# Attention and mixture of experts on one core: the first maximum chunk of a step ahead of the gate products on VectorE

## The chip, the core and the metric

The program runs on one core of a Trainium2 chip. The metric is the device time of one execution in microseconds (us), as the median of several runs. The core has five engines that matter here: TensorE (PE, with its weight loads shown apart as PEld), VectorE (DVE), ScalarE (ACT), GpSimd (POOL) and SyncE (SP, which only issues transfers). Each engine works through its own instructions in the order in which they are written; between engines only semaphores hold one back.

## What is computed

Sixteen batch items of 256 rows and 128 channels go through one transformer layer. Cut to what matters:

```python
x = x + attention(layernorm(x))      # 16 heads of 8 channels, relative positions
x = x + experts(layernorm(x))        # 8 experts, each row goes to the one with the largest logit

attn = q @ k.T * scale + rel         # rel: q times an embedding of the clipped distance
attn = softmax(attn, axis=-1)        # over 256 keys, with the row maximum subtracted
out  = (attn @ v) @ Wo.T + bo

xs = x * (sigmoid(top_logit) * mask_of_expert)
out = out + (xs @ w_up.T) * silu(xs @ w_gate.T) @ w_down.T
```

## The kernel before

One batch item passes through a pipeline of several loop steps; a step works on different parts of six items at once. The loop (`run`, L305) has 13 steps, i = 2 to 14, written out without a branch. What comes before fills the pipeline, what comes after drains it. In step i the engines' lists (`step_all`, one for each engine: L924 for PE, L1380 for ACT, L1921 for DVE, L2230 for POOL) treat:

- i+1 (`i1`): the scores for the row maxima. They are made in 16 chunks, n = 0 to 15, of all 16 heads by 32 queries by 128 keys. `max_chunk` (L576) on PE writes chunk n into the PSUM bank MX0 or MX1, by n's parity; `maxima` (L1747, the instruction at L1756) on DVE takes the maximum of each row of the bank into MXR. Chunk n may overwrite its bank when the maxima of chunk n-2 are taken: PE waits for the semaphore `s_tr`. DVE waits for `s_mx_full`.
- i (`i0`): the scores again, for the softmax: `score_chunk` on PE into the banks SC0 and SC1, `exps` (L1131) on ACT out of them into PT.
- i-1 (`m1`): values times probabilities (`pv`, L710), its turning and division by the row sum on DVE (`out_turn` to `out_back`, the last at L1739, which leaves OC), the cut of OC into two 16-bit halves on POOL (`attention`, at L2105 and L2107), and the output projection (`project_out`) on PE into the bank BB.
- i-2 (`m2`): the experts. `gate_up` on PE leaves gate and up products in the bank BA, `gates_scale` on ACT (L1288) moves them to GUF, `gate_tanh` on ACT (L1367) makes GE = tanh of half the gate. Then the two **gate products** on DVE: `hidden_gate` (L1688, the instruction at L1693) makes GS = (GE + 1) * gate, and `hidden_product` (L1696, the instruction at L1703) makes HF = 0.5 * GS * up. POOL cuts HF into H16 (`hidden`, again at L2105 and L2107); PE turns it (`h_turn`, L752, into BB), ACT copies it out (`turned_h`, HT, L1212), DVE masks it (HM, L1789), PE multiplies with the down weights in the next step (`down_half`).

POOL's list in a step is: the cut of OC, the cut of HF, the cut of the query and key projections of i+2 (`qk`, 640 columns), then the two layernorm scales, the rest of the cuts and sums. What SP writes to memory of the queries and keys waits for the third of these cuts.

Nothing plans the order: it is the order of the calls in the four `step_all`. Around the place of the change PE's list is

```python
gate_up(m2, 0); gate_up(m2, 1)
project_qk(i2)
max_chunk(i1, 0); max_chunk(i1, 1)
score_chunk(i0, 0)
down_half(m3, 0)
score_chunk(i0, 1)
max_chunk(i1, 2)        # waits for maxima(i1, 0)
project_out(m1)
```

In the first step there is no i-3, so `down_half` is left out; in the last there is no i+2, so `project_qk` is left out, and ACT's `qk` too.

The text says "chunk n" for a chunk of `max_chunk`, and "maxima n" for its instruction on DVE.

Of the kernel before, what the change touches and what calls it, by code (L numbers as in the profile page):

```python
# [103 lines left out]
def build(nc, x, w_all, small, b_rows, dist_t, key_rest, ident16, ident32, sel, sel4, wide_k, flat_q, turned_q,  # L104
          out):
    with ExitStack() as ctx:
# [1398 lines left out]
        def _(dve):  # L1505
            v = nc.vector

            def ln1_stats(bt):
                if not bt.there():
                    return  # L1510
                if (due := bt.by(-1).count(4, 4)) is not None:
                    dve.wait_ge(s_ln1, due)
                dve.wait_ge(s_xf[bt.par], bt.half(16, 16))
                for t in range(NT):
                    v.bn_stats(ST1[:, t, :], XF[bt.par][:, t, :]).then_inc(s_ln1, 1)

            def ln1_aggregate(bt):

                if not bt.there():
                    return  # L1520
                if (due := bt.by(-1).count(2, 2)) is not None:
                    dve.wait_ge(s_xnf, due)
                dve.wait_ge(s_ln1, bt.count(4, 2))
                apart(dve, bt)
                for t in range(NT):
                    v.bn_aggr(MV1[:, t, :], ST1[:, t, :]).then_inc(s_ln1, 1)
# [161 lines left out]
            def hidden_gate(bt):  # L1688

                if not bt.there():  # L1690
                    return
                dve.wait_ge(s_ge, bt.count(1, 1))
                v.scalar_tensor_tensor(GS[:, :, :], GE[:, :, :], 1.0, GUF[:, :, 0, :],  # L1693
                                       ALU.add, ALU.mult).then_inc(s_h, 1)

            def hidden_product(bt):  # L1696

                if not bt.there():
                    return
                dve.wait_ge(s_h, bt.count(2, 1))  # L1700
                if (due := bt.by(-1).count(2, 2)) is not None:
                    dve.wait_ge(s_h16, due)
                v.scalar_tensor_tensor(HF[:, :, :], GS[:, :, :], 0.5, GUF[:, :, 1, :],  # L1703
                                       ALU.mult, ALU.mult).then_inc(s_h, 1)

            def out_turn(bt, half):

                if not bt.there():
                    return
                if half == 0:  # L1710
                    if (due := bt.by(-1).count(3, 2)) is not None:
                        dve.wait_ge(s_on, due)
                dve.wait_ge(s_pv_full, bt.count(2, half + 1))
                v.transpose(OT[:, 2 * half:2 * half + 2, :, :].rearrange("p g b r -> p (g b r)"),
                            pv_bank(bt, half)[:, :]).then_inc(s_ot, 1)

            def out_norm(bt):

                if not bt.there():
                    return  # L1720
                dve.wait_ge(s_ot, bt.count(2, 2))
                v.reciprocal(RD[:, :, :], OT[:, :, :, C]).then_inc(s_on, 1)

            def out_scale(bt):
                if not bt.there():
                    return
                dve.wait_ge(s_on, bt.count(3, 1))
                v.tensor_tensor(ON[:, :, :, :].rearrange("p b g c -> p g b c"), OT[:, :, :, 0:C],
                                RD[:, :, :].rearrange("p g (b o) -> p g b o", o=1).to_broadcast([P, NG, 8, C]),
                                ALU.mult).then_inc(s_on, 1)  # L1730

            def out_back(bt):

                if not bt.there():
                    return
                dve.wait_ge(s_on, bt.count(3, 2))
                if (due := bt.by(-1).count(2, 2)) is not None:
                    dve.wait_ge(s_oc16, due)
                v.transpose(OC[:, :], ON[:, :, :, :].rearrange("p b g c -> p (b g c)")).then_inc(s_on, 1)  # L1739
# [7 lines left out]
            def maxima(bt, n):  # L1747

                if not bt.there():
                    return  # L1750
                lb, rt = n // 2, n % 2
                if n == 0:
                    if (due := bt.by(-1).count(1, 1)) is not None:
                        dve.wait_ge(s_mt_full, due)
                dve.wait_ge(s_mx_full, bt.count(NCH, n + 1))
                v.tensor_reduce(  # L1756
                    MXR[:, rt, :].rearrange("p (j g b) -> p g j b", j=4, b=8)[:, :, :, lb],
                    MX[n % 2][:, :].rearrange("p (h l) -> p h l", l=QR), axis=AX_X, op=ALU.max,
                    apply_transpose=True).then_inc(s_tr, 1)
# [118 lines left out]
            def max_cut(bt):  # L1878

                if not bt.there():  # L1880
                    return
                dve.wait_ge(s_mt_full, bt.count(1, 1))
                if (due := bt.by(-1).count(2, 2)) is not None:
                    dve.wait_ge(s_m16, due)
                v.tensor_reduce(MN[:, :], BA[:, 0:NT * P].rearrange("p (q l) -> p l q", q=4 * NT), axis=AX_X,
                                op=ALU.max).then_inc(s_m16, 1)

            def max_scale(bt):
                if not bt.there():
                    return  # L1890
                dve.wait_ge(s_m16, bt.count(2, 1))
                if (due := bt.by(-1).half(64, 64)) is not None:
                    dve.wait_ge(s_m[1 - bt.par], due)
                v.tensor_scalar(M16[:, :], MN[:, :], -1.0 / MSCALE, None, ALU.mult).then_inc(s_m16, 1)

            def masks(bt):
                if not bt.there():
                    return
                dve.wait_ge(s_eid, bt.count(1, 1))
                if (due := bt.by(-1).count(2, 2)) is not None:  # L1900
                    dve.wait_ge(s_xm, due)
                if (due := bt.by(-1).count(NE // 2, NE // 2)) is not None and not ends(bt):
                    dve.wait_ge(s_mh, due)
                for e in range(NE):
                    v.tensor_scalar(MK[:, e, :], EIDL if ends(bt) else EID[:, :], float(e), None, ALU.is_equal).then_inc(s_mk, 1)

            def rows_mask(bt, t):
                if not bt.there():
                    return
                if t == 0:  # L1910
                    if (due := bt.by(-1).count(1, 1)) is not None:
                        dve.wait_ge(s_gu_full, due)
                    dve.wait_ge(s_x2t, bt.count(1, 1))
                    dve.wait_ge(s_mk, bt.count(NE, NE))
                x = slice(P * t, P * t + P)
                for s in range(2):
                    last = v.tensor_tensor(XM[:, s, :, x], X2T[:, s:s + 1, x].to_broadcast([P, NE, P]),  # L1917
                                           MK[:, :, x], ALU.mult)
                last.then_inc(s_xm, 1)

            def step_all(trip, u):  # L1921
                i3, i1, i0, m1, m2 = [Batch(trip, u + k) for k in (3, 1, 0, -1, -2)]
                ln1_stats(i3)
                ln1_aggregate(i3)
                max_cut(i0)
                max_scale(i0)
                masks(m2)
                rows_mask(m2, 0)
                rows_mask(m2, 1)
                out_turn(m1, 0)  # L1930
                out_turn(m1, 1)
                out_norm(m1)
                out_scale(m1)
                out_back(m1)
                hidden_gate(m2)
                hidden_product(m2)
                maxima(i1, 0)
                maxima(i1, 1)
                maxima(i1, 2)
                attended(m1)  # L1940
                maxima(i1, 3)
                ln2_stats(m1)
                maxima(i1, 4)
                ln2_aggregate(m1)
                maxima(i1, 5)
                maxima(i1, 6)
                maxima(i1, 7)
                hidden_mask_first(m2)
                maxima(i1, 8)
                maxima(i1, 9)  # L1950
                hidden_mask_second(m2)
                maxima(i1, 10)
                maxima(i1, 11)
                maxima(i1, 12)
                logits_max(m1)
                maxima(i1, 13)
                logits_less(m1)
                maxima(i1, 14)
                logits_number(m1)
                logits_first(m1)  # L1960
                maxima(i1, 15)
# [385 lines left out]
```

## Time and profile before

| | |
|---|---|
| median of 3 runs | 427.01 us (427.0 to 427.41) |
| the profiled execution's own time | 428.49 us |
| its span, first to last instruction | 426.7 us |
| PE busy in the span | 398.3 us, 93% |
| DVE busy | 361.9 us, 85% |
| ACT busy | 296.2 us, 69% |
| POOL busy | 182.1 us, 43% |
| PE's granted clock | 0.996 of full |

The profile is of one execution. The rows below are lines of its views: a start in us from the start of the span, a duration, the engine, the line in the program, what is written and read. A number in brackets at the end of a row is the idle time of that engine just before, and who ended it.

### The profile page before, as it was taken

The page shows a single profiled execution, that of the slowest core. Times are in us where ns is not written, and L with a number is a line of the kernel's source. Part 1 is how long each engine was busy: PE and PEld are TensorE (multiplying, and loading weights), DVE is VectorE, ACT ScalarE, POOL GpSimd, SP SyncE. Part 2 cuts the span into 40 slices and gives each one's busy share as a digit, 9 for nine tenths or more (in the row PEclk, how much of TensorE's full clock was granted, in tenths as well). Part 3 has the DMA queues.
Part 4 walks back from the last instruction along what each step waited for, and adds up shares of the span by engine and source line. Part 5 has one row for each costly group of instructions (what it writes and reads, how often), then busy time and mean ns, then how long its engine had stood idle before and what let it go on. Part 6 is the DMA issues. An engine that isn't in the chain of part 4 may idle for free.

```text
span 426.7 us, 18827 instructions
## 1 busy us (share of the span) xinstructions
PE 398.3 (93%) x7840; PEld 353.3 (83%) x7840; DVE 361.9 (85%) x902; ACT 296.2 (69%) x606; POOL 182.1 (43%) x319
## 2 busy tenths in 40 slices
PE   8898898999999999999999999999999999999866
PEld 3787677798989899898989898988989898979635
DVE  4888558899898999989899989899889898898776
ACT  7655638686877778687878777786978686656221
POOL 4569516371635545453626355454536160311010
PEclk9999989999999999999999999999999999999999
DMA  7420846748392938376574929283755749000000
GB/s 266 128 77 22 225 73 201 128 148 168 121 205 58 226 69 236 76 223 109 172 157 129 199 59 241 62 228 74 220 98 184 133 134 188 10 17 14 4 13 26
DMA packets 83061, 54.62 MB, mean 128 GB/s; under 512 B 7840, under 2 KB 76832, under 8 KB 82848
## 3 DMA queue, kind: packets, MB, share of 16 engines
q1 hardware_dynamic: 81536, 53.36, 50.5%
q8 instruction: 62, 1.02, 1.1%
q10 hardware_dynamic: 1440, 0.06, 0.3%
q14 instruction: 23, 0.19, 0.2%
HBM read 31.31 MB, written 21.63 MB: 124 GB/s over the span
## 4 chain that ended last, share of the span: by engine, by line
PE 60%; ACT 19%; DVE 14%; issue 4%; POOL 2%; DMA 1%; ACTq 0%; POOLq 0%; DVEq 0%
PE MX L566 8%; ACT PT L1131 8%; PE SC L566 7%; PE PO L710 7%; PE BC L710 6%; DVE MXR L1756 6%; PE SC L572 5%; PE MX L572 5%; PE BA L544 3%; PE BA L546 3%; ACT QA L1174 3%; PE BA L545 3%; DVE GS L1693 2%; ACT X2F L1274 2%; ACT GUF L1288 2%
## 5 line engine op out<-in xcount | busy, mean ns | idle before, releaser
L1756 DVE TRANSPOSE_TENSOR_REDUCE MXR<-MX 128x16 f32<-128x512 f32 x256 | 176.7, 705 | 20.1 <-PE MX L572 13.8
L1131 ACT ACTIVATE PT<-SC 128x512 f32<-128x512 f32 x248 | 146.2, 606 | 42.1 <-PE SC L572 37.9
L566 PE MATMUL MX<-Z,K 128*128 128x128 f16 (+1 forms) x1056 | 102.1, 216 | 8.8 <-DVE MXR L1756 7.0
L566 PE MATMUL SC<-Z,K 128*128 128x128 f16 x992 | 95.8, 217 | 3.6 <-ACT PT L1131 1.5
L566 PEld LDWEIGHTS MX<-Z,K 128*128 128x128 f16 x1056 | 65.7, 97 | 14.9 <-DVE MXR L1756 13.8
L572 PE MATMUL MX<-R,TZ 128*128 128x64 f16 x1354 | 69.5, 192 | 0.0
L566 PEld LDWEIGHTS SC<-Z,K 128*128 128x128 f16 x992 | 63.4, 97 | 6.6 <-ACT PT L1131 5.9
L572 PE MATMUL SC<-R,TZ 128*128 128x64 f16 x1270 | 65.1, 192 | 0.0
L572 PEld LDWEIGHTS MX<-R,TZ 128*128 128x128 f16 x1354 | 56.6, 97 | 0.0
L572 PEld LDWEIGHTS SC<-R,TZ 128*128 128x128 f16 x1270 | 53.1, 97 | 0.0
L544 PE MATMUL BA<-W,XM 128*128 128x128 f16 x248 | 42.6, 220 | 1.1 <-DVE XM L1917 1.1
L545 PE MATMUL BA<-W,XM 128*128 128x128 f16 x248 | 42.5, 219 | 0.0
L546 PE MATMUL BA<-W,XM 128*128 128x128 f16 x248 | 42.5, 219 | 0.0
L1917 DVE TENSOR_TENSOR XM<-X2T,MK 128x1024 f16<-128x1024 f16 x64 | 40.0, 684 | 2.1
L2105 POOL TENSOR_SCALAR OC<-OC 128x256 f16<-128x256 f32 x14 | 5.7, 407 | 83.7 <-DVE OC L1739 83.7
L710 PE MATMUL PO<-PT,VS 128*32 128x256 f32 x512 | 32.9, 396 | 2.6 <-ACT PT L1131 1.8
L544 PEld LDWEIGHTS BA<-W,XM 128*128 128x128 f16 x248 | 24.2, 98 | 7.7 <-issue 7.7
L710 PE MATMUL BC<-PT,VS 128*32 128x256 f32 x480 | 29.5, 380 | 0.0
L710 PEld LDWEIGHTS PO<-PT,VS 128*32 128x32 f32 x512 | 19.0, 112 | 11.9 <-issue 6.7
L1317 ACT ACTIVATE MH<-MK 64x1024 f16<-64x1024 f16 x26 | 27.3, 1048 | 0.3
L710 PEld LDWEIGHTS BC<-PT,VS 128*32 128x32 f32 x480 | 19.6, 111 | 7.0 <-issue 0.3
L1288 ACT ACTIVATE GUF<-BA,RP 128x128 f32<-128x128 f32 x28 | 8.8, 364 | 23.9 <-PE BA L546 23.9
(295 smaller groups left out, 887.8 us busy)
## 6 DMA issues: line engine op xcount, KB each, us to landing
R<-turned_q SPq DMA_DIRECT2D x56, 256.0 KB, 5.5
turned_q<-QA SPq DMA_DIRECT2D x14, 512.0 KB, 3.5
K<-wide_k SPq DMA_DIRECT2D x14, 384.0 KB, 4.9
flat_q<-QK SPq DMA_DIRECT2D x28, 128.0 KB, 2.0
turned_q<-QA SPq DMA_DIRECT2D x14, 256.0 KB, 4.2
Z<-flat_q SPq DMA_DIRECT2D x56, 64.0 KB, 3.5
wide_k<-QK SPq DMA_DIRECT2D x14, 192.0 KB, 2.0
XF<-in_x SPq DMA_DIRECT2D x16, 128.0 KB, 4.2
```

The source lines that it names most:

```text
L544: mm(out_ap, stat(0), mov(0), start=start, stop=False, skip_group_check=True)
L545: mm(out_ap, stat(0), mov(1), start=False, stop=False, skip_group_check=True)
L546: return mm(out_ap, stat(1), mov(0), start=False, stop=stop, skip_group_check=True)
L566: last = mm(o[:, :, split:QR], keys_of, moving[:, :, split:QR], start=g == 0 and not split, stop=g == NG - 1 and not groups, skip_group_ch ...
L572: last = mm(outs[:, :, q - 8 * lb, :], TZ[:, at:at + P], rel[:, :, q, :], start=False, stop=q == groups[-1], skip_group_check=True)
L710: last = mm(pv_bank(bt, half)[32 * j:32 * j + 32, L * gg:L * gg + L], VS[bt.b % 3][:, rt, h, :], PT[:, rt, h, :], start=rt == 0, stop=rt = ...
L1131: copy(PT[:, rt, :, QR * lb:QR * lb + QR], score_bank(bt, n)[:, :].rearrange("p (h l) -> p h l", h=NH), ACT.Exp, scale=SCALE).then_inc(s_e ...
L1174: copy(QA[:, s, :, 0:L].rearrange("p a (x z) -> p a x z", z=4)[:, :, :, 0], QK16[:, s, 0:L].rearrange("p (x a) -> p a x", a=4), ACT.Copy). ...
L1288: last = copy(GUF[:, t, :, :].rearrange("p a i -> p (a i)"), BA[:, D * t:D * t + D], ACT.Copy, scale=RP1[:, t:t + 1])
L1317: copy(MH[rows, :, :], MK[rows, :, :].rearrange("p (e a) l -> p a e l", a=2)[:, a], ACT.Copy).then_inc(s_mh, 2)
L1756: v.tensor_reduce(MXR[:, rt, :].rearrange("p (j g b) -> p g j b", j=4, b=8)[:, :, :, lb], MX[n % 2][:, :].rearrange("p (h l) -> p h l", l= ...
L1917: last = v.tensor_tensor(XM[:, s, :, x], X2T[:, s:s + 1, x].to_broadcast([P, NE, P]), MK[:, :, x], ALU.mult)
```

## The change

DVE's `step_all` calls `maxima(i1, 0)` ahead of `hidden_gate(m2)` and `hidden_product(m2)`, where before it came behind them. No instruction is added or left out, on any engine, and no wait: each instruction waits for the same semaphores as before. The 13 steps change alike.

```diff
                 out_back(m1)
+                maxima(i1, 0)
                 hidden_gate(m2)
                 hidden_product(m2)
-                maxima(i1, 0)
                 maxima(i1, 1)
                 maxima(i1, 2)
                 attended(m1)
```

VectorE's list in the first loop step, around the place, as a difference of the two programs (`s_ge` is raised by ACT's tanh, `s_mx_full` by PE's chunks, `s_mt_full` by PE's turning of the previous item's maxima):

```order
 L1739 STREAM_TRANSPOSE OC<-ON 128x256 [waits s_oc16,s_on]
+L1756 TENSOR_REDUCE MXR<-MX0 128x4x4 [waits s_mx_full,s_mt_full]
 L1693 SCALAR_TENSOR_TENSOR GS<-GE,GUF 128x128 [waits s_ge]
 L1703 SCALAR_TENSOR_TENSOR HF<-GS,GUF 128x128 [waits s_h]
-L1756 TENSOR_REDUCE MXR<-MX0 128x4x4 [waits s_mx_full,s_mt_full]
 L1756 TENSOR_REDUCE MXR<-MX1 128x4x4 [waits s_mx_full]
```

The maxima of chunk 0 (MX0) now stand behind the turning of the attention output and ahead of both products; the maxima of chunk 1 (MX1) stay behind them.

TensorE's list in the first loop step, at the place where it waits for what moved; it is the same in both programs:

```order
L566 MATMUL MX0<-Z0,K40 128x128 [waits s_kl1,s_r1,s_tr,s_z1,s_v]
L572 MATMUL MX0<-R0,TZ 128x16x4 x8
L566 MATMUL MX1<-Z0,K40 128x128 [waits s_tr]
L566 MATMUL SC0<-Z2,K42 128x128 [waits s_exp,s_m0]
L572 MATMUL SC0<-R2,TZ 128x16x4 x8
L566 MATMUL SC1<-Z2,K42 128x128 [waits s_exp]
L566 MATMUL MX0<-Z0,K40 128x128 [waits s_tr]
L566 MATMUL MX0<-Z0,K40 128x128 x3
L572 MATMUL MX0<-R0,TZ 128x16x4 x8
L544 MATMUL BB<-W16,OC16 128x128 [waits s_eid,s_oc16]
```

The second MX0 group that starts with a wait for `s_tr` is chunk 2: it waits for the instruction that moved on VectorE, and nothing of TensorE's own list moved.

## Rows read from the trace of the kernel before

**Rows 1.** Busy time by engine in one step (us from:to, length, busy, clock, DMA).

```profile
177.50:200.88 23.38, 22.87 (x480) 20.94 (x477) 21.13 (x53) 18.40 (x39) 11.03 (x21) 1.00 0.63 151
```

**Rows 2.** The chain that ended last, one step: start, us, what.

```profile
176.98 0.32 ACT GE L1367
177.33 0.77 DVE GS L1693
178.33 0.72 DVE MXR L1756
...
181.75 0.42 ACT HT L1212
```

**Rows 3.** Timeline of TensorE's weight loads: chunk 2 in six of the 13 steps.

```profile
85.65 0.23 PEld L566 LDWEIGHTS MX<-Z,K 128*128 128x128 f16 x4 [0.99 <-DVE MXR L1756]
...
108.97 0.23 PEld L566 LDWEIGHTS MX<-Z,K 128*128 128x128 f16 x4 [0.35 <-DVE MXR L1756]
...
179.09 0.23 PEld L566 LDWEIGHTS MX<-Z,K 128*128 128x128 f16 x4 [0.35 <-DVE MXR L1756]
...
272.60 0.23 PEld L566 LDWEIGHTS MX<-Z,K 128*128 128x128 f16 x4
...
342.71 0.23 PEld L566 LDWEIGHTS MX<-Z,K 128*128 128x128 f16 x4 [0.35 <-DVE MXR L1756]
...
366.03 0.23 PEld L566 LDWEIGHTS MX<-Z,K 128*128 128x128 f16 x4 [1.00 <-DVE MXR L1756]
```

**Rows 4.** Timeline of TensorE, one step: end of chunk 0, chunk 4, the turning of H16.

```profile
176.94 0.40 PE L572 MATMUL MX<-R,TZ 128*128 128x64 f16 x8
...
180.81 0.39 PE L566 MATMUL MX<-Z,K 128*128 128x128 f16 x4
...
181.27 0.39 PE L742 MATMUL BB<-I,H 128*128 128x128 f16 x4
```

**Rows 5.** Timeline of VectorE, the same step.

```profile
177.33 0.76 DVE L1693 SCALAR_TENSOR_TENSOR GS<-GE,GUF 128x128 f32<-128x128 f32 x1 [0.64 <-ACT GE L1367]
178.12 0.29 DVE L1703 SCALAR_TENSOR_TENSOR HF<-GS,GUF 128x128 f32<-128x128 f32 x1
178.33 2.15 DVE L1756 TRANSPOSE_TENSOR_REDUCE MXR<-MX 128x16 f32<-128x512 f32 x3
...
183.72 1.50 DVE L1756 TRANSPOSE_TENSOR_REDUCE MXR<-MX 128x16 f32<-128x512 f32 x2 [0.51 <-PE MX L572]
```

**Rows 6.** Timeline of GpSimd, the same step: second halves of the cuts.

```profile
177.27 0.67 POOL L2107 TENSOR_TENSOR OC<-OC 128x256 f16<-128x256 f32 x1
...
178.99 0.67 POOL L2107 TENSOR_TENSOR H<-HF,H 128x256 f16<-128x256 f32 x1
...
180.44 1.40 POOL L2107 TENSOR_TENSOR QK<-QKF,QK 128x640 f16<-128x640 f32 x1
```

**Rows 7.** Timeline of VectorE: GS in the disturbed step, and in the drain.

```profile
271.14 0.46 DVE L1693 SCALAR_TENSOR_TENSOR GS<-GE,GUF 128x128 f32<-128x128 f32 x1 [0.94 <-ACT GE L1367]
...
389.72 0.26 DVE L1693 SCALAR_TENSOR_TENSOR GS<-GE,GUF 128x128 f32<-128x128 f32 x1
```

**Rows 8.** Timeline of ScalarE, typical step: the second copy of the queries, in QA.

```profile
183.82 0.78 ACT L1174 ACTIVATE QA<-QK 128x256 f16<-128x256 f16 x1
```

**Rows 9.** Timeline of the first step: TensorE's chunks 0 and 4, GpSimd's cut of OC.

```profile
83.54 0.40 PE L572 MATMUL MX<-R,TZ 128*128 128x64 f16 x8
...
83.83 0.68 POOL L2107 TENSOR_TENSOR OC<-OC 128x256 f16<-128x256 f32 x1
...
87.37 0.39 PE L566 MATMUL MX<-Z,K 128*128 128x128 f16 x4
```

**Rows 10.** Timeline of the last step: end of chunk 0, chunk 4, the cut of OC.

```profile
363.24 0.40 PE L572 MATMUL MX<-R,TZ 128*128 128x64 f16 x8
...
364.21 0.67 POOL L2107 TENSOR_TENSOR OC<-OC 128x256 f16<-128x256 f32 x1
...
367.75 0.39 PE L566 MATMUL MX<-Z,K 128*128 128x128 f16 x4
```

## The prediction, made before the changed kernel ran

> **What bounds the kernel now.** TensorE is busy for 93% of the span at full clock (table above), and one steady loop step takes 23.38 us, of which it is busy for 22.87 [rows 1]. So the views to read are those that show where TensorE waits, not who is busy most. The chain that ended last passes once in each step from ScalarE's GE to VectorE's GS and HF, from there to the maxima of chunk 0, and from these to TensorE; later it passes through the turning of H16 to ScalarE's HT [rows 2]. What the reader is to see there: the maxima of chunk 0 need nothing of GE or GS, they only stand behind them in VectorE's list. The weight loads of chunk 2 then show what this costs TensorE [rows 3]: 0.35 us idle in an ordinary step, with VectorE's maxima as releaser. I found that wait of 0.35 or 0.36 in ten of the 13 steps (first and last of the ten at 108.97 and 342.71). In the first step it is 0.99 us and in the last 1.00, since there TensorE has less to do between chunks 0 and 2. In one step, at 272.60, there is none: TensorE was some 0.3 us late there (its 272.60 against 179.09 + 4 x 23.38 = 272.61 for a step that had waited), and its own delay covered VectorE's.
>
> **What the change does to one steady step.** Chunk 0 is full when its last group ends, 176.94 + 0.40 = 177.34 [rows 4]; GS began at 177.33, on GE [rows 5]. The two things for which VectorE waits come in the same 0.02 us, so the order of the two is free to choose and no new idle time comes on VectorE: maxima 0 start at about 177.37 in place of GS. They take some 0.72 (three took 2.15 [rows 5]) and end at 178.09. Before they ended at 178.33 + 0.72 = 179.05, so they are 0.96 us earlier. TensorE is ready for chunk 2 at 179.09 - 0.35 = 178.74 [rows 3], later than 178.09 + 0.04. It therefore goes on without a wait: **0.35 us gained**, not 0.96; what is late next is TensorE's own work of score chunk 1.
>
> What is moved behind is GS and HF. GS can start at 178.01 to 178.09. How long it takes is the one unknown. In the loop it took 0.76, in the drain 0.26 for the same shape, and 0.46 in the disturbed step, where it began at 271.14 instead of 177.33 + 4 x 23.38 = 270.85 [rows 5, 7]. So its end stayed where it was, and what fixes that end is not GE: in the typical step GpSimd is in the second half of the cut of OC until 177.27 + 0.67 = 177.94 [rows 6], and GS ends 0.15 later. Behind the maxima GS starts after 177.94. I take 0.26 (nearest: a row of the same instruction with GpSimd idle), and keep 0.76 as the other end. HF (0.29) then ends at 178.60, or at 179.10, against 178.41 before: 0.19 to 0.69 later. The maxima themselves need not stretch beside GpSimd: maxima 1 ran beside the cut of HF (178.99 to 179.66 [rows 6]) and the three still took 2.15.
>
> The Trainium skill has a rule for this (SBUF — State Buffer, section "Who interferes with whom"): a VectorE instruction with two SBUF inputs contends with a GpSimd instruction that reads SBUF, the first to start keeps the other out for its whole length, and a tensor_reduce on trn2 never contends. By that rule GS would have begun at 177.94 and ended at 178.20, where the row says 178.09; the trace agrees within 0.11 us. With it the sum is the one below; without it (0.76 behind the maxima too) it would be about 0.5 us smaller in all, by the terms of the first and last step.
>
> **Who waits for what was moved behind.** HF feeds GpSimd's cut, whose second half ended at 179.66, that is 1.25 after HF; new 179.85, at worst 180.35. TensorE turns H16 at 181.27, in the new kernel at 180.92 [rows 4]: cover 1.07, at worst 0.57. Behind this cut GpSimd has the queries' and keys' cut, which ended at 181.84 [rows 6] and comes 0.19 to 0.69 later (182.03 to 182.53); ScalarE's copy needs it at 183.82 - 0.35 = 183.47 [rows 8], so cover of at least 0.94. SyncE's writes of queries and keys wait for the same cut; they come later by as much, but its later issues wait for ScalarE's copy, which comes earlier. The change issues no DMA itself. On VectorE, maxima 1 end at 179.2 to 179.8, where they ended at 179.77 before (178.33 + 2 x 0.72), and chunk 3, behind chunk 2, the projection and a score chunk, has no wait for them in the trace. Maxima 2 wait for chunk 2 to be full, which is itself 0.35 earlier; with the long GS they end at 180.4, as before (178.33 + 2.15 = 180.48), and chunk 4 needs them at 180.81 - 0.35 = 180.46 [rows 4]: that is the tightest place, and it still loses under 0.05. VectorE's later idle 0.51 in front of maxima 6 [rows 5] takes up the rest. From the turning of H16 on the chain stays on ScalarE, from HT through the second QA copy and beyond [rows 2, 8], so 0.35 earlier there is 0.35 earlier at the step's end; VectorE and GpSimd follow with unchanged spacing.
>
> **First step.** Chunk 0 is full at 83.94 [rows 9], maxima 0 end at 84.69, chunk 2 can start at 84.73 in place of 85.65 [rows 3]: 0.92 at that place. GpSimd's cut of OC ends at 84.51 [rows 9], before GS. Maxima 2 then end at about 86.5, and chunk 4 would want them at 87.37 - 0.92 = 86.45: 0.13 goes there. **0.79**; with the long GS about 0.4.
>
> **Last step.** Chunk 0 is full at 363.64 [rows 10], maxima 0 end at 364.39; TensorE is ready for chunk 2 at 366.03 - 1.00 = 365.03. GpSimd still cuts OC until 364.88 [rows 10], so GS ends at about 365.1, HF at 365.35, maxima 1 at 366.0, maxima 2 at 366.65; chunk 4 wants them at 367.75 - 1.00 = 366.75. **1.00**; 0.6 if something on VectorE is slower by that much.
>
> **Sum.** Ten steps x 0.355 = 3.55, the disturbed step 0 (if TensorE is late again somewhere; 0.35 if not), first 0.79, last 1.00: 5.34, say 5.4 us. Against the profiled execution's own 428.49 that is 423.1; the median of the runs is 1.5 lower, and I carry the difference over: 427.01 - 5.4 = **421.6 us**, 1.3% less. Bounds of the sum: 10 x 0.35 + 0.4 + 0.6 = 4.5 and 11 x 0.36 + 0.92 + 1.00 = 5.9, so 421.1 to 422.5.
>
> **Rivals.** (a) *Half of it.* A place covered above by less than 0.35 gives way in each steady step: chunk 4 behind maxima 2 is the candidate, if two-input work on VectorE stretches behind the maxima as before and maxima too take 0.1 more. Then some 0.15 is left of 0.35: 1.5 to 2 for the steady steps, 1.2 for the two others, 424. For it: the cover there is only 0.05 with the long GS. Against: GpSimd's rows end before GS starts.
> (b) *No change.* Some wait that the trace hides under this one holds every step at 23.38: for the turning of H16 to stay at 181.27, its input would have to come 1.4 us later than forecast. Nothing in the rows is that near; 427.0.
> (c) *Slower.* The products now stand behind a wait for TensorE's chunk 0, and behind them GpSimd's two cuts, the turning and ScalarE's gapless run. The price is paid once HF ends later than 180.92 - 1.25 - 0.05 = 179.62, and the gain is used up at 179.97; that is, when chunk 0 is full 1.4 us after GE is there. It was 0.01 in the typical step. Chunk 0 waits for transfers of queries and keys as well; were it held for 2 us in each of 13 steps, each would lose 0.6 net: 427 + 8 = 435.
>
> **Chances.** Forecast 0.80, (a) 0.07, (b) 0.08, (c) 0.05. Within 0.2% (0.85 us, about what a measurement of this kernel can tell from no change) stands (b); so faster 0.87, same 0.08, slower 0.05. The range is the sum's bounds with the spread of the runs (0.4) on both sides, 420.8 to 423.0.
>
> **What would show it.** Right: steady steps of 23.03 us; chunk 2's weight loads with no idle time; GS at 0.26 to 0.3, directly behind maxima 0; TensorE turning H16 3.98 us after the second matmul group of chunk 0 begins (181.27 - 176.94 = 4.33, less 0.35). Wrong: the 0.35 reappears as a wait at chunk 3 or 4, or in front of the turning of H16, or ScalarE waits in front of the QA copies, or chunk 0 comes late.

## The result, and the profile after

Beside each other on one chip, eight executions of each, the changed kernel took **423.36 us** (median; 422.82 to 425.7) and the kernel before 427.37 (426.96 to 428.14): ratio 0.9913, interval 0.9892 to 0.9935. It is faster by 4.0 us, where 5.4 was forecast. The predicted time was 421.6, and the measured one lies 0.36 above the upper end of the range. Later executions of the unedited changed kernel had medians of 422.11 (five, where before had 427.71 beside it) and 422.34 (six, beside 427.37). So two questions are open behind the prediction: did each step gain what was forecast, and where did the remaining 1.4 us go?

| | before | after |
|---|---|---|
| span of the profiled execution | 426.7 us | 421.0 us |
| one steady step | 23.38 | 23.02 |
| TensorE busy in the span | 93% | 94% |
| chain that ended last: TensorE, VectorE | 60%, 14% | 69%, 8% |

One steady step by engine, with the same columns as [rows 1] (TensorE's matmuls, weight loads, VectorE, ScalarE, GpSimd, then clock, DMA share and GB/s):

```profile
174.16:197.18 23.02, 22.68 (x480) 20.94 (x477) 20.66 (x53) 18.38 (x39) 11.01 (x21) 1.00 0.65 153
```

Two things are to be seen. The step is 0.36 shorter, and VectorE's busy time fell from 21.13 to 20.66: the same 53 instructions became 0.47 us cheaper. The timelines say which. First VectorE, as [rows 5]:

```profile
174.16 0.72 DVE L1756 TRANSPOSE_TENSOR_REDUCE MXR<-MX 128x16 f32<-128x512 f32 x1 [0.76 <-PE MX L572]
174.80 0.25 DVE L1693 SCALAR_TENSOR_TENSOR GS<-GE,GUF 128x128 f32<-128x128 f32 x1
175.09 0.29 DVE L1703 SCALAR_TENSOR_TENSOR HF<-GS,GUF 128x128 f32<-128x128 f32 x1
175.29 1.55 DVE L1756 TRANSPOSE_TENSOR_REDUCE MXR<-MX 128x16 f32<-128x512 f32 x2
...
180.08 1.50 DVE L1756 TRANSPOSE_TENSOR_REDUCE MXR<-MX 128x16 f32<-128x512 f32 x2 [0.50 <-PE MX L572]
```

GS took 0.76 in front of the maxima and takes 0.25 behind maxima 0. GpSimd, beside it, as [rows 6]:

```profile
173.98 0.68 POOL L2107 TENSOR_TENSOR OC<-OC 128x256 f16<-128x256 f32 x1
...
175.96 0.67 POOL L2107 TENSOR_TENSOR H<-HF,H 128x256 f16<-128x256 f32 x1
```

The cut of OC ends at 173.98 + 0.68 = 174.66, ahead of GS, where in the kernel before GS had begun 0.06 into it. TensorE in the same step, as [rows 4] (second group of chunk 0, then the turning of H16):

```profile
173.66 0.40 PE L572 MATMUL MX<-R,TZ 128*128 128x64 f16 x8
...
177.63 0.38 PE L742 MATMUL BB<-I,H 128*128 128x128 f16 x4
```

From the one to the other it is 3.97 us, where it was 4.33. And weight loads as in [rows 3], of the first loop step's chunk 6 and of the typical step's chunk 2:

```profile
87.07 0.23 PEld L566 LDWEIGHTS MX<-Z,K 128*128 128x128 f16 x4 [0.32 <-DVE MXR L1756]
...
175.41 0.27 PEld L566 LDWEIGHTS MX<-Z,K 128*128 128x128 f16 x4
```

Chunk 2 waits for nothing. In the waits of the loop (us 75 to 380; engine, line, who released it: total, times, longest) the row `PEld MX L566 <- DVE MXR L1756` shrank from 8.7 us in 25 waits to this:

```profile
PEld MX L566 <- DVE MXR L1756: 3.3, 13, 0.3
```

The 3.3 that are left belong to other chunks, 0.25 at chunk 14 in twelve steps and the 0.32 above, and not to chunk 2.

The last loop step is where the forecast had GS still meeting the cut, and so it does. VectorE and GpSimd there:

```profile
358.21 0.72 DVE L1756 TRANSPOSE_TENSOR_REDUCE MXR<-MX 128x16 f32<-128x512 f32 x1
358.69 0.67 POOL L2107 TENSOR_TENSOR OC<-OC 128x256 f16<-128x256 f32 x1
358.85 0.66 DVE L1693 SCALAR_TENSOR_TENSOR GS<-GE,GUF 128x128 f32<-128x128 f32 x1
```

GS is stretched to 0.66, and still nobody waits: this step went from 24.05 to 23.06, that is 0.99 shorter. The first went from 23.34 to 22.52 (each from one GE to the next).

But not every steady step is 23.02. In this execution one took 23.57 and one 23.10. The long one holds these weight loads:

```profile
266.33 0.10 PEld L572 LDWEIGHTS MX<-R,TZ 128*128 128x128 f16 x1 [0.29 <-issue]
...
266.79 0.23 PEld L566 LDWEIGHTS SC<-Z,K 128*128 128x128 f16 x4 [0.21 <-DMA Z<-M]
```

TensorE stands for 0.29 us with no wait that the profile shows ("issue"), then for 0.21 on a transfer. Experiment 4 comes back to both steps.

### The profile page after: what moved, and what is told of

The parts are those of the page before. It is cut to its first block, busy times and chain, and to the rows that moved or that the text cites. A ratio compares the mean times of both kernels' runs of the same rounds, so it can differ in the third digit from the quotient of the medians.

```text
span 421.0 us, 18827 instructions
## 1 busy us (share of the span) xinstructions
PE 396.7 (94%) x7840; PEld 353.6 (84%) x7840; DVE 356.4 (85%) x902; ACT 296.2 (70%) x606; POOL 181.6 (43%) x319
## 4 chain that ended last, share of the span: by engine, by line
PE 69%; ACT 16%; DVE 8%; issue 4%; POOL 2%; POOLq 0%; ACTq 0%; DVEq 0%
PE MX L566 9%; PE SC L566 9%; ACT PT L1131 8%; PE PO L710 8%; PE BC L710 6%; PE SC L572 6%; PE MX L572 6%; PE BA L544 4%; DVE MXR L1756 3%; PE BA L546 3%; PE BA L545 3%; ACT QA L1174 3%; ACT X2F L1274 2%; PE MX L540 2%; ACT HT L1212 1%
## 5 line engine op out<-in xcount | busy, mean ns | idle before, releaser
L1756 DVE TRANSPOSE_TENSOR_REDUCE MXR<-MX 128x16 f32<-128x512 f32 x256 | 178.2, 707 | 29.3 <-PE MX L572 23.7
L566 PE MATMUL MX<-Z,K 128*128 128x128 f16 (+1 forms) x1056 | 102.0, 216 | 6.1 <-DVE MXR L1756 3.4
L566 PE MATMUL SC<-Z,K 128*128 128x128 f16 x992 | 95.8, 217 | 3.3 <-ACT PT L1131 1.3
L566 PEld LDWEIGHTS MX<-Z,K 128*128 128x128 f16 x1056 | 66.2, 97 | 10.3 <-DVE MXR L1756 8.0
L566 PEld LDWEIGHTS SC<-Z,K 128*128 128x128 f16 x992 | 63.3, 97 | 6.4 <-ACT PT L1131 5.9
```

The costliest lines, as they stand in the source:

```text
L566: last = mm(o[:, :, split:QR], keys_of, moving[:, :, split:QR], start=g == 0 and not split, stop=g == NG - 1 and not groups, skip_group_ch ...
L1756: v.tensor_reduce(MXR[:, rt, :].rearrange("p (j g b) -> p g j b", j=4, b=8)[:, :, :, lb], MX[n % 2][:, :].rearrange("p (h l) -> p h l", l= ...
```

## Experiments

**1. The same two kernels again.** The profiled execution of before had a second peculiarity besides its offset. TensorE's first product of probabilities and values in the fill took 3.55 us there, and 1.93 in the profiled execution of the changed kernel. The row of before:

```profile
51.91 3.55 PE L710 MATMUL PO<-PT,VS 128*32 128x256 f32 x32 [0.78 <-ACT PT L1131]
```

and two windows of before across it (same columns as above; the clock is the number behind GpSimd's):

```profile
51.90:53.50 1.60, 1.59 (x17) 1.03 (x21) 0.00 (x0) 0.00 (x0) 0.00 (x0) 0.55 1.24 178
53.50:55.10 1.60, 1.60 (x20) 1.04 (x16) 0.00 (x0) 0.00 (x0) 0.00 (x0) 0.50 1.25 192
```

The granted clock is half there, the 1.2 GHz level, after 0.78 us in which TensorE stood idle for ScalarE. To see whether this belongs to every execution, both kernels ran again without an edit.

> The kernel before, unchanged, for a second trace and more times. In the first trace the loop's steady step took 23.38 us, and TensorE ran at about half its clock for one stretch of some 1.7 us in the first item's product of probabilities and values (fill of the pipeline, near 52 us). Theory A (that stretch lies elsewhere in each execution and costs what the engine had to do there): the steps are again 23.38 us with 0.35 us of wait at chunk 2, the stretch of lower clock lies at another place, and the time is 427.4 within 1. Theory B (the stretch belongs to this kernel at this place): it lies near 52 us again.

> The changed kernel, unchanged, for a second trace. Forecast of theory A: steady steps of 23.02 us, no wait at chunk 2, from the first tanh of the loop (GE) to the last one in it 276.3 us as in the first trace (276.26), and a time of 423.4 within 1; what differs from the first trace is where the stretch of lower clock lies and the few places where TensorE is late by 0.1 to 0.6 us on its own. Theory C (the changed loop itself is slower in ordinary executions than in the one profiled): steady steps above 23.1 us.

(In a row of the profile "issue" stands where it names no releaser.) Before: 427.46 (426.91 to 428.48, 12 executions; the kernel before beside it 427.71, ratio 0.9993, 0.9978 to 1.0009), span 426.1, with every steady step as in the first trace (the late one too) and no half-level stretch in the fill. After: 422.11 (421.42 to 423.52, 5), ratio 0.9869 (0.9838 to 0.99), span 420.3, clock 1.00 throughout; that is 0.3 below what theory A allowed for it, while its steps are those of A and not of C. One steady step is 23.40 there, 0.39 too long, and this row is in it:

```profile
105.18 0.24 PEld L566 LDWEIGHTS MX<-Z,K 128*128 128x128 f16 x4 [0.47 <-issue]
```

From that product to the first GE of the loop it is 83.52 - 51.91 = 31.61 us in the first trace of before and 82.78 - 52.78 = 30.00 in the second, so the fill's loss of 1.6 us was real, and not in every execution. Nor was it in one alone: the profiled execution of experiment 7 has the half level at the same place and 84.02 - 52.41 = 31.61 us again. Theory B's place comes back, though not each time. Not all of the loss shows in the span, since the product itself began 0.87 earlier there: the part of the fill ahead of it differs by up to 1.0 us between executions (51.81 to 52.78 in the seven traces of the two kernels).

The late step of 105.18 has a cause, though the row says "issue". Chunk 0 waits for R among others, and the last of the four transfers that bring R, issued by SyncE at 98.15, landed at 105.00:

```profile
L411 SPq DMA_DIRECT2D R<-turned_q x1: 488/488/488, 98.2 to 98.2; - x1
...
DMA to landing us min/median/max: 6.9/6.9/6.9
```

The weight load follows 0.17 behind the landing. It does so in all nine steps of the 14 traces here that have "issue" in front of the first weight load of chunk 0: this one, one each in the later runs behind_1 (landing at 197.83), late_after (105.27) and c12_early (290.56), and the five of behind_2, no less than 6.6 us after the issue. So this lateness is a late transfer, and not TensorE's own.

**2. Is it GpSimd's read that stretches GS?** The order stays that of before; the second half of the cut of OC writes zeros in place of a difference, so it reads nothing (it leaves the low half of the attention output out).

```diff
 # kernel before, L2189
-cut(bt, OC16[:, 0, :], OC16[:, 1, :], OC[:, :], s_oc16, 2, 0)
+apart(pool, bt)
+g.tensor_scalar(OC16[:, 0, :], OC[:, :], 1.0, 0.0, ...).then_inc(s_oc16, 1)
+pool.wait_ge(s_oc16, bt.count(2, 1))
+g.memset(OC16[:, 1, :], 0.0).then_inc(s_oc16, 1)
```

> The order of before, but on GpSimd the second half of the cut of OC is a memset to zero and reads nothing from SBUF (the low half of the attention output is left out of the projection). Theory L (GS takes 0.76 us because GpSimd's reading of SBUF keeps VectorE's second input out): GS takes 0.25 to 0.3 us, the maxima of chunk 0 end 0.5 us earlier, at 178.55 instead of 179.05 where TensorE is ready at 178.74, so the wait of 0.35 at chunk 2 is gone although the order is that of before: steady steps of 23.0, and about the time of the changed kernel, 423. Rival M (GS is long for another reason, such as reading what ScalarE has just written): GS stays 0.76 and the time 427.

423.13 (422.46 to 425.24, 6), ratio 0.9894 (0.9861 to 0.9927): 4.6 of the 5.6 us that the changed kernel gained beside it, without the change. VectorE and GpSimd of this kernel:

```profile
174.43 0.29 DVE L1693 SCALAR_TENSOR_TENSOR GS<-GE,GUF 128x128 f32<-128x128 f32 x1 [0.63 <-ACT GE L1367]
...
174.97 1.31 DVE L1756 TRANSPOSE_TENSOR_REDUCE MXR<-MX 128x16 f32<-128x512 f32 x2
```

```profile
174.35 0.31 POOL L2192 MEMSET OC<- 128x256 f16 x1
```

GS starts at the same moment, on GE, 0.08 into GpSimd's instruction, and takes 0.29 in place of 0.76, in all 13 steps. The memset is also shorter than the subtraction, 0.31 against 0.67, so the run changes two things. But it ran on for 0.23 us after GS had started; a GS held until its end, as in the kernel before (ending 0.15 behind GpSimd), would have taken 0.38. So an engine can hold another back without a semaphore: here one's reading of SBUF made the other's instruction longer.

In the steady steps chunk 2 has no wait, and they are 23.01. What cost TensorE its 0.35 there was therefore not that the products stand first, but those 0.47 us of stretch: products of 0.29 + 0.29 in front of the maxima cost nothing. In the first and the last step, where TensorE has less to do ahead of chunk 2, they do cost something even unstretched, and these steps are 22.84 and 23.60 where the changed kernel has 22.52 and 23.06:

```profile
83.85 0.23 PEld L566 LDWEIGHTS MX<-Z,K 128*128 128x128 f16 x4 [0.49 <-DVE MXR L1756]
...
360.10 0.23 PEld L566 LDWEIGHTS MX<-Z,K 128*128 128x128 f16 x4 [0.54 <-DVE MXR L1756]
```

The Trainium skill (SBUF — State Buffer, section "Who interferes with whom") says that a VectorE instruction with two inputs in SBUF contends with a GpSimd instruction that reads SBUF, and not with one that only writes it. The trace agrees, 0.29 beside the memset against 0.76 beside the subtraction.

**3. The first and the last step's share.** The new order in the eleven middle steps only.

```diff
+middle = 2 < 2 * trip + u < NB - 2
+if middle:
+    maxima(i1, 0)
-maxima(i1, 0)
 hidden_gate(m2)
 hidden_product(m2)
+if not middle:
+    maxima(i1, 0)
```

> The new order in the eleven steps between the first and the last, the old one in these two. By the sum of the prediction the middle steps are worth 11 x 0.35 = 3.9 us less what TensorE's own lateness covers, and the two ends 0.8 + 1.0: so 1.8 us above the changed kernel, near 425.1, and 2.3 to 3.5 below before. Rival (the ends give nothing that reaches the end of the program): the same time as the changed kernel, 423.4.

423.75 (423.26 to 425.38, 6), ratio 0.991 (0.9882 to 0.9939). Its span is 422.1, 1.8 over that of the whole change run beside it (420.3), and its median 1.6 over. Neither figure can be exact, as the starts and the late steps of the two differ by some tenths; the waits are. The two waits are back at chunk 2 of the first and the last step:

```profile
84.85 0.23 PEld L566 LDWEIGHTS MX<-Z,K 128*128 128x128 f16 x4 [0.99 <-DVE MXR L1756]
...
361.39 0.23 PEld L566 LDWEIGHTS MX<-Z,K 128*128 128x128 f16 x4 [1.01 <-DVE MXR L1756]
```

From GE to GE the first step is 23.33 and the last 24.07, 0.81 and 1.01 over the changed kernel's. The terms 0.79 and 1.00 stand; so the missing 1.4 us is not in them. The 425.1 that was expected lay 1.35 too high, as it was reckoned from 423.4 for the changed kernel, and that took 422.11 beside it.

**4. More profiles of the changed kernel.** Three, to see what differs between a short and a long execution.

> The changed kernel again, unchanged: its executions were spread over 421.4 to 425.7 us, those of before over 426.8 to 428.7 but for one, and both traces of it so far were among its shorter ones. Theory D (the wait that was removed had also been slack: TensorE's own small lateness, 0.2 to 0.5 us at changing places with nothing as releaser, was covered by it and now reaches the end): in a longer execution the loop has several steps above 23.01 us, each with an idle time of TensorE that has 'issue' or a transfer as releaser. Theory E (the spread comes from the stretch at lower clock alone): all steps at full clock are 23.01 but for one, and a longer execution has more than one such stretch. Theory F: the loop is the same and what is outside it differs by up to 3 us.

> As the first of these looks: D several loop steps of 23.1 to 23.5 us with an idle time put down to issue or a transfer, E the length follows the stretches at lower clock alone, F the loop is 276 us and the rest differs.

> As the first of these looks: D several loop steps of 23.1 to 23.5 us with an idle time put down to issue or a transfer, E the length follows the stretches at lower clock alone, F the loop is 276 us and the rest differs.

Medians of two executions each: 422.57, 422.56 and 421.51 (ratios 0.9886, 0.9886 and 0.9861, the last with 0.9842 to 0.9881), beside 427.37 (7) for before. The five traces of the changed kernel:

| trace | time | loop | late steps | drain |
|---|---|---|---|---|
| first profile | 422.82 | 299.32 | +0.55, +0.08 | 39.54 |
| again_after | 422.11 | 299.04 | +0.39 | 38.7 |
| look_1 | 422.16 | 298.90 | +0.19 | 38.7 |
| look_2 | 422.52 | 298.66 | none | 39.64 |
| look_3 | 421.53 | 298.65 | none | 38.7 |

The loop is taken from the GE of its first step to that of the drain, the drain from there to the end of the span. Where the drain is 0.9 longer, TensorE runs at half level in its next to last product. Its row in look_2, then in look_3:

```profile
390.26 3.52 PE L710 MATMUL PO<-PT,VS 128*32 128x256 f32 x32 [1.01 <-ACT PT L1131]
```

```profile
390.21 1.93 PE L710 MATMUL PO<-PT,VS 128*32 128x256 f32 x32 [1.01 <-ACT PT L1131]
```

In the first profile of the changed kernel a window inside it shows the clock:

```profile
392.20:393.90 1.70, 1.70 (x20) 1.06 (x16) 1.27 (x2) 0.00 (x0) 0.00 (x0) 0.50 0.00 0
```

The engine did the same ahead of both rows, and stood idle for 1.01 us both times; in one execution the clock fell and in the other not. The execution with neither this nor a late step is look_3: 421.53. The first profile shows the sum against it: 0.67 in the loop and 0.84 in the drain, less 0.21 because its loop began that much earlier, is 1.3, and 421.53 + 1.3 = 422.8. Of the theories on record, D's several late steps appeared in none of the three, and E's stretch is all that look_2 adds; but all three profiles are of short executions.

Each of the eight executions in the first measurement of the changed kernel had a mean clock of 0.996, as the traces with such a stretch have. That alone does not say that each lost 0.9 us. Two other executions of the changed kernel with 0.996 took 421.50 and 421.51, as little as any. In experiment 5 both profiled executions have the stretch elsewhere, near 410 us behind an idle time of TensorE of 1.8, with drains of 38.8, that is 0.1 lost at most. And of the executions of the kernel before that ran beside and in the experiments, the twelve with 0.996 have a median of 427.66 and the 37 with 1.00 one of 427.67. Where the stretch lay in the seven executions that were not profiled stays open.

Two kinds of late step recur. One is the late transfer of experiment 1. The other keeps its place: in eight of the 14 traces here, of either kernel, the eighth step of the loop is longer than its neighbours, by 0.09 to 0.31 us (23.68 in both traces of before; 23.10 in the first profile of the changed kernel and 23.20 in look_1), and the delay arises each time within the products of probabilities and values, ahead of this weight load (in before; a step earlier the same load is at 243.50, 23.68 before it):

```profile
267.18 0.10 PEld L544 LDWEIGHTS BA<-W,XM 128*128 128x128 f16 x1 [0.41 <-issue]
```

What delays the engine there no view shows. The 0.55 of the first profile is of neither kind: 0.21 of it is another transfer (Z), and the 0.29 ahead of that has no cause in the profile.

**5. Was the wait that the change removed also slack?** In the kernel before, TensorE waited 0.35 us at chunk 2 for VectorE. If TensorE comes late there by less, nobody should lose. To test it, five matmuls whose result is overwritten are put ahead of score chunk 1 of every loop step, in both kernels.

```diff
+if n == 1 and 2 <= bt.b < NB - 1:
+    for _ in range(5):
+        mm(score_bank(bt, n)[:, 0:P], K4[bt.b % 3][:, 0, 0:P], Z[bt.b % 3][:, :, 0, 0:QR], ...)
 chunk(score_bank(bt, n), bt, n).then_inc(s_sc_full, 1)
```

> The kernel before, with five more 128x128 matmuls on TensorE in each loop step, directly in front of score chunk 1 (they write a part of its bank that the chunk then writes anew): 5 x 0.056 = 0.28 us of its own lateness between chunks 0 and 2. Theory D (the wait of 0.35 at chunk 2 is also slack): it is hidden there, the steps stay 23.38, the time stays 427.5 within 0.5. Rival (lateness of TensorE costs the same in either kernel): 13 x 0.28 = 3.6 us more, 431.

> The changed kernel with the same five matmuls in each step. Theory D: nothing covers them, steady steps of 23.01 + 0.28 = 23.29, and 13 x 0.28 = 3.6 us more than the changed kernel: 422.4 + 3.6 = 426.0, so that most of the change's gain is gone. Rival: some other slack takes them, 422.4 to 424.

Both beside 427.86 for before (20 executions). In before the five matmuls cost nothing: 427.78 (427.09 to 428.59, 12), ratio 0.9998 (0.9989 to 1.0008). In the changed kernel they cost 3.4 us: 425.77 (425.15 to 427.69, 9), ratio 0.996 (0.9947 to 0.9973), where the change alone has 422.34 in experiment 4 (beside a before of 427.37, so 0.5 of the 3.4 may belong to the measurement). One step of the first, then of the second:

```profile
175.84:199.21 23.37, 23.04 (x486) 21.22 (x484) 21.11 (x52) 18.40 (x38) 11.03 (x21) 1.00 0.62 151
```

```profile
199.15:222.45 23.30, 22.96 (x486) 21.22 (x483) 20.64 (x52) 18.39 (x39) 11.03 (x21) 1.00 0.64 151
```

TensorE's busy time rose in both, by 23.04 - 22.87 = 0.17 and 22.96 - 22.68 = 0.28; the step grew only in the second, by 0.28. The same lateness is free before the change, and paid in full in a steady step after it (in the first step only 0.1 of it: 22.63).

**6. How far behind may the products go?** One and two groups of maxima further back.

```diff
 maxima(i1, 0)
-hidden_gate(m2)
-hidden_product(m2)
 maxima(i1, 1)
 maxima(i1, 2)
+hidden_gate(m2)
+hidden_product(m2)
 attended(m1)
```

(behind_2; in behind_1 the two calls stand between maxima 1 and maxima 2.)

> The products behind the maxima of chunks 0 and 1. HF ends 0.65 us later than in the changed kernel, the cut of HF 0.65 later, and TensorE is ready to turn H16 0.98 us after that cut now ends: so by the prediction's cover of 1.0 us no wait there, steady steps of 23.01 and the time of the changed kernel, 422.4. Rival (GpSimd's queue behind it, with the layernorm scale that ScalarE's norm needs, has less room): a wait of 0.1 to 0.4 us a step, 424 to 427.

> The products moved two places further, behind the maxima of chunks 0, 1 and 2. Maxima 2 end near 2.0 us after maxima 0 would begin plus the wait for chunk 2 (full 2.05 us after chunk 0), so GS starts about 2.75 us after chunk 0 is full instead of 0.7, HF ends 3.3 after it instead of 1.25. The cut of HF ends 1.25 later, 4.55 after, while TensorE is ready to turn H16 at 3.6 after it: theory of the prediction (the point from which it costs lies 1.0 us behind where HF now ends): a new wait of about 1 us at the turning, ScalarE's copies later by as much, steady steps near 24.0, and the time 12 to 14 us above the changed kernel, 435. Rival (the step has room behind the turning): no wait of TensorE that reaches the end, 423.

behind_1: 423.57 (423.16 to 424.64, 4), ratio 0.9908 (0.9891 to 0.9924), 1.2 over what was expected. No wait appears in front of the turning of H16, and a steady step is as in the changed kernel:

```profile
151.72:174.73 23.01, 22.67 (x481) 20.93 (x479) 20.61 (x52) 18.39 (x39) 10.99 (x21) 1.00 0.64 154
```

But the first step is 23.53 instead of 22.52. GpSimd's layernorm scale, behind the cuts, ended 1.0 later, 0.6 for its place and 0.4 as it took longer itself; ScalarE waited for it, and TensorE for ScalarE:

```profile
89.94 0.88 ACT L1274 ACTIVATE X2F<-X,NM,RS 128x128 f32<-128x128 f32 x2 [0.42 <-POOL NM L2136]
```

```profile
91.35 0.23 PEld L566 LDWEIGHTS SC<-Z,K 128*128 128x128 f16 x4 [0.81 <-ACT PT L1131]
```

That is the rival of this run, in one step of 13. The late transfer at 197.83 (experiment 1) adds 0.7 in another.

behind_2: 438.76 (437.02 to 439.64, 4), ratio 1.0251 (1.0224 to 1.0279). HF's cut on GpSimd is now late for TensorE's turning of H16, in every step. One step, VectorE in it, the weight load at the turning, and the waits of the loop:

```profile
180.14:204.23 24.09, 22.84 (x481) 20.98 (x479) 20.70 (x52) 18.43 (x38) 10.96 (x21) 1.00 0.63 147
```

```profile
180.61 1.31 DVE L1756 TRANSPOSE_TENSOR_REDUCE MXR<-MX 128x16 f32<-128x512 f32 x2 [0.76 <-PE MX L572]
182.57 0.72 DVE L1756 TRANSPOSE_TENSOR_REDUCE MXR<-MX 128x16 f32<-128x512 f32 x1 [0.65 <-PE MX L572]
183.22 0.25 DVE L1693 SCALAR_TENSOR_TENSOR GS<-GE,GUF 128x128 f32<-128x128 f32 x1
183.50 0.29 DVE L1703 SCALAR_TENSOR_TENSOR HF<-GS,GUF 128x128 f32<-128x128 f32 x1
```

```profile
185.09 0.23 PEld L742 LDWEIGHTS BB<-I,H 128*128 128x128 f16 x4 [0.98 <-POOL H L2107]
```

```profile
PEld BB L742 <- POOL H L2107: 12.7, 13, 1.0
...
PEld MX L566 <- issue: 2.6, 5, 0.9
```

12.7 us in 13 waits, so 0.98 in each. Two groups of maxima are 1.3 us of work, but the products fall back by more, since maxima 2 first wait for TensorE to fill chunk 2 (0.65 idle ahead of 182.57): HF ends 183.50 + 0.29 - 180.10 = 3.69 us after chunk 0's second group begins (at 180.10 here), where it was 1.72 in the changed kernel. That is rival (c)'s mechanism with its point of decision: one group further back is covered, two are not. The time is 3 to 4 us over what was expected of this run (435); the row with "issue" holds 2.6 of them. All five of these waits end 0.17 behind the landing of a transfer of R (at 107.38, 228.70, 253.44, 277.60 and 373.93). The cut of queries and keys, on which these transfers depend, ends 7.07 us after GE here, against 5.11 in the changed kernel: the products moved too far also take the transfers' room.

**7. Can the next wait be taken away too?** In a steady step of the changed kernel TensorE still waits 0.25 us for maxima, at chunk 14. Here chunk 12 stands ahead of score chunk 11 and the logits, so that work without a wait lies behind it.

```diff
 max_chunk(i1, 11)
+max_chunk(i1, 12)
 score_chunk(i0, 11)
 logits(m1)
-max_chunk(i1, 12)
 score_chunk(i0, 12)
```

> A try at a version that beats the changed kernel: in each step TensorE makes chunk 12 of the maxima ahead of score chunk 11 and the logits. In the trace the wait of 0.25 us at chunk 14 goes back over maxima 12 to chunk 12 being full. Chunk 12 comes some 0.6 us earlier, maxima 11 and 12 then follow one another, maxima 12 end 0.2 earlier, so 0.18 of the 0.25 should go, and up to 0.1 comes back at chunk 15 behind maxima 13: 0.1 to 0.2 us a step, 1.3 to 2.3 us in all, 420 to 421. Rival (VectorE from maxima 11 to 15 has no idle time and sets the end of the step alone): no change, 422.4.

423.47 (421.71 to 424.53, 6), ratio 0.9894 (0.9873 to 0.9916): no gain. The step is 23.01 as in the changed kernel, and a wait of 0.18 stands at chunk 15, with the same releaser:

```profile
235.15 0.23 PEld L566 LDWEIGHTS MX<-Z,K 128*128 128x128 f16 x4 [0.18 <-DVE MXR L1756]
```

The expected gain did not come, and the time is the rival's: this fits VectorE's maxima setting the pace in this stretch, with TensorE's order only choosing the chunk at which it shows.

## Why the prediction was right in its mechanism and wrong in its number

**What bounds the kernel: right.** TensorE's 0.35 us at chunk 2 was the wait that set the step; it went, and VectorE's share of the chain fell from 14% to 8%.

**The steady step: right.** Forecast 0.355 and 23.03 us; measured 0.36 and 23.02 (23.01 in most steps, 0.37 less). The turning of H16 came 3.97 after chunk 0's second group begins, forecast 3.98. What is late next is TensorE's own work, as said.

**The length of GS: right.** Taken at 0.26, with 0.76 as the other end: 0.25. The reason given, GpSimd's cut of OC, is shown by experiment 2, which left the order alone. It also shows something that the prediction did not draw from its own rows: without the stretch there would have been no wait to remove in a steady step. (The prediction puts a long GS at "about 0.5 us" less gain; its own terms for the first and last step give 0.8.)

**Who waits for the products: right for this change.** No wait at the turning of H16, at chunk 4 or at the QA copies. Experiment 6 is consistent with the cover of about 1 us at the turning: behind_1 stays inside it, and in behind_2, where HF ends 1.97 later, the turning is held by 0.98. Two things were left out. Moved past maxima 2, the products stand behind a second wait for TensorE as well. And behind GpSimd's cuts stands its layernorm scale, for which the prediction gave no cover: in the first step of behind_1 it was the place that gave way.

**First and last step: right.** Forecast 0.79 and 1.00, measured 0.82 and 0.99; the two together 1.8 in experiment 3.

**The sum: right in its terms, and 0.46 low for an execution without late steps.** Forecast 5.34, with nothing for the disturbed step. From the GE of the first step to that of the drain the kernel before takes 304.46 and 304.57 in its two traces, with a late step in each, and 304.45 in late_before, which has none; the changed kernel takes 298.66 in the two traces without one. That is 5.8, or 11 x 0.36 + 0.82 + 0.99. With the late steps of the five traces it is 5.1 to 5.8. The three measurements of the whole time, each against the kernel before beside it, gave 4.0, 5.6 and 5.0. That look_3 took 421.53, the predicted time, is partly luck: the base was 0.36 too low and the gain of such an execution 0.46 too small.

**The number: wrong, in the step "the median of the runs is 1.5 lower, and I carry the difference over: 427.01 - 5.4", with the 0.4 of spread on both sides of the range.** Two things were missing in it.

First, the base. It was the median of three runs, 427.01. With 8, 7, 17 and 20 executions the kernel before has 427.37, 427.37, 427.71 and 427.86, so the base was too low by 0.36 beside the result. The prediction lay 1.76 under the median; 0.36 of it is this, 1.4 is a smaller gain (4.0 against 5.4). With 427.37 the upper end of the range would have been 423.36, which is what was measured. The offset of 1.5 between the profiled execution (428.49) and the median was carried over unexplained. A part of it could be read in the trace: TensorE at half level in the fill, 1.6 us there; but as this execution had begun early, its span is longer than that of the second trace by only 0.6.

Second, for those 1.4 us, the range had no term above the sum for what can come late in the changed kernel. The 0.35 us at chunk 2 was a loss and a buffer at once. The prediction saw this in one place, the disturbed step, and priced it: gain 0, since TensorE's own delay had used the wait. But it treated it as one event of one execution. The wait absorbed that lateness in either of the kernel's traces (both have one step of 23.68 followed by one of 23.06, which gives 0.32 back); in the changed kernel a late step is paid, 0.19, 0.39 and 0.63 us in three of five traces and nothing in two. Experiment 5 shows the rule in a pure form, 0 against 3.4 us. Part of this lateness came on a path that the prediction named and gave no cover in us, the transfers that chunk 0 waits for: the cut ahead of them ends 5.11 after GE in place of 4.87, and the step is 0.36 shorter. The half-level stretch in the drain is the other piece, 0.84 in the profiled execution.

These two make up the whole 1.3 us between that execution (422.82, the shortest of its eight) and the undisturbed one. The median of the eight lies another 0.54 higher. So for one execution the cause of the miss is shown, and for the median it is open. Lateness alone, by the five traces, is worth 0.2 us on average and 0.6 at most; 0.6 on top of the sum would have moved the end of the range to 423.6.

What the runs do not settle: where the stretch at half level lay in the first eight executions of the changed kernel apart from the profiled one, and why its place changes; what delays TensorE in the eighth step in eight of 14 traces; what the 0.29 us at 266.33 are, where no transfer landed; and what the longest executions of the changed kernel (425.1 and 425.7) held, since none of them was profiled. That such an execution is only a sum of the two disturbances above was not shown.

## What to carry to other kernels

Where one engine's list holds work for which another engine stands idle, and behind something with a later due time, swap them and gain what that engine waited, not what the instruction moved; then look for the first place where the moved work is wanted, since a place too far (two groups of maxima instead of one) turned 1% of gain into 2.5% of loss. A wait on the engine that bounds the kernel is also the slack that hides what comes late ahead of it: widen the range by the lateness seen anywhere in the trace, and ask of every transfer that the loop waits for how long before its use it lands, since a shorter step takes from that too. And before an offset between profile and median is carried over, look for its cause in the trace; a stretch at a lower clock can be in one execution and not in the next.

## What the runs showed of the hardware that was not expected

- TensorE's granted clock fell to 0.50 to 0.55 (the 1.2 GHz level) in the product that follows an idle time of 0.78 us in the fill, or 1.01 in the drain, in some executions and not in others of the same kernel. The product took 3.52 or 3.55 in place of 1.93 us. In the fill this cost its full 1.6 us (two traces), in the drain 0.9. Near 410 us, behind an idle time of 1.8, it cost 0.2 at most (three traces).
- A VectorE product of 128 x 128 with both inputs in SBUF took 0.25 to 0.29 us alone or beside GpSimd's memset, and 0.66 to 0.79 when it started inside a GpSimd subtraction that reads SBUF. Maxima, which read PSUM, showed 0.72 either way.
- TensorE's waits for the last transfer of R are put down to "issue" in the profile; they are recognised by the weight load that follows 0.17 us behind the landing, 6.6 to 8.2 us after the issue of the transfer.
- Another delay of TensorE, 0.09 to 0.31 us, comes at the same place of the program in eight of 14 traces, with no cause in the profile.
